# Recommendation tower in fp32: later weight split, dense input by dimension, dense products between quarter units

**Trace summary.** The page is one execution under the profiler, slowest core; times in us unless marked ns, Lnnn a source line. Parts: engine busy times, 40 slices in busy tenths (PEclk is TensorE's granted clock), DMA queues, the critical chain, the costliest instruction groups (busy, mean ns, idle before and its releaser), DMA issues.

```text
span 374.0 us, 14497 instructions
## 1 busy us (share of the span) xinstructions
PE 343.7 (92%) x6276; PEld 312.1 (83%) x6276; DVE 302.1 (81%) x935; ACT 177.6 (48%) x293; POOL 263.8 (71%) x276
## 2 busy tenths in 40 slices
PE   2798869999989999999999999899999999999957
PEld 1797758998789978999789977799789987999746
DVE  1889788997889959998799959899589968994461
ACT  5489882444434542544534542444523543354403
POOL 5888777777777777777777777777777777777200
PEclk9999969999999999999999999999999999999999
DMA  7997653243332433243332433133332332122100
GB/s 160 257 259 195 164 126 80 56 114 85 87 87 58 105 93 90 51 106 94 85 88 59 102 102 83 51 93 93 80 107 57 85 88 80 53 56 53 31 4 0
DMA packets 20391, 34.74 MB, mean 93 GB/s; under 512 B 7651, under 2 KB 10357, under 8 KB 20328
## 3 DMA queue, kind: packets, MB, share of 16 engines
q0 software_dynamic: 8704, 17.84, 21.5%
q1 hardware_dynamic: 11624, 15.98, 14.6%
HBM read 33.79 MB, written 0.01 MB: 90 GB/s over the span
## 4 chain that ended last, share of the span: by engine, by line
PE 76%; SPq 9%; DVE 5%; DMA 3%; ACT 3%; issue 3%; ACTq 0%
PE ps L798 17%; PE ps L744 17%; PE ps L745 15%; PE ps L781 13%; PE ps L766 9%; DVE pairs L641 4%; DMA w1p<-in_b 3%; SPq L332 3%; SPq L313 2%; SPq L338 2%; PE ps L792 2%; PE ps L832 2%; ACT X L387 1%; PE ps L846 1%; DVE pairs L655 1%
## 5 line engine op out<-in xcount | busy, mean ns | idle before, releaser
L379 POOL DMA_INDIRECT rows<-in_tbl,idx x272 | 263.6, 969 | 84.9 <-issue 80.5
L609 DVE TENSOR_SCALAR onehot<-ps 125x256 fp32r<-125x256 f32 x590 | 200.7, 416 | 0.2 <-DVEq L596 0.2
L744 PE MATMUL ps<-onehot,table_hi 125*128 125x256 f32 x608 | 159.4, 298 | 6.0 <-DVE onehot L609 4.2
L745 PE MATMUL ps<-onehot,table_lo 125*128 125x256 f32 x608 | 153.3, 288 | 0.0
L744 PEld LDWEIGHTS ps<-onehot,table_hi 125*128 125x128 f32 x608 | 118.9, 196 | 12.9 <-issue 11.7
L745 PEld LDWEIGHTS ps<-onehot,table_lo 125*128 125x128 f32 x608 | 119.5, 196 | 0.0
L451 ACT COPY X<-ps 128x256 f32<-128x256 f32 x72 | 48.5, 697 | 96.9 <-PE ps L745 64.3
L781 PE MATMUL ps<-X 128*32 128x26 f32 x4096 | 58.6, 195 | 9.0 <-issue 5.9
L781 PEld LDWEIGHTS ps<-X 128*32 128x32 f32 x4096 | 46.3, 111 | 24.3 <-issue 15.2
L570 DVE COPY X<-ps 128x512 f32<-128x512 f32 x28 | 33.5, 1196 | 39.4 <-PE ps L766 39.4
L387 ACT COPY X<-ps 128x384 f32<-128x384 f32 (+1 forms) x52 | 54.6, 1055 | 13.1 <-PE ps L766 12.7
(11 more groups left out here) (60 smaller groups left out, 296.2 us busy)
## 6 DMA issues: line engine op xcount, KB each, us to landing
ids_i<-in_ids_kept SPq DMA_DIRECT2D x31, 250.0 KB
rows<-in_tbl,idx POOLq DMA_INDIRECT x272
raw<-in_tbl SPq DMA_DIRECT2D x7, 448.0 KB
raw<-in_tbl SPq DMA_DIRECT2D x2, 560.0 KB
rows<-in_dense SPq DMA_DIRECT2D x16, 64.0 KB
w1d<-in_w SPq DMA_DIRECT2D x2, 256.0 KB, 10.5
w_raw<-in_w SPq DMA_DIRECT2D x1, 512.0 KB, 14.1
w1p<-in_w SPq DMA_DIRECT2D x2, 246.0 KB
```

Of the source, the lines that this page charges most:

```text
L379: nc.gpsimd.indirect_dma_start(out=rows[:, t % SLOTS, GATHERED.index(col), :], out_offset=None, in_=tables[col - 1], in_offset=bass.Indire ...
L609: nc.vector.tensor_scalar(onehot[0:ROWS_P, q % RING, :], ps[0:ROWS_P, ID_BANKS[i // 2 % 2], half], float(c), None, ALU.is_equal).then_inc( ...
L744: nc.tensor.matmul(selected(j), table_hi[0:ROWS_P, AT[f] + c, :], hot, start=c == 0, stop=False)
L745: nc.tensor.matmul(selected(j), table_lo[0:ROWS_P, AT[f] + c, :], hot, start=False, stop=c == last_c).then_inc(s_used, 1)
```

**Old kernel.**

| | us |
|---|---|
| time, median of 3 runs | 377.49 (375.5 to 379.32) |
| time of the profiled execution | 375.78 |
| its span in the profile | 374.0 |
| PE busy | 343.7 (92%) |
| DVE busy | 302.1 (81%) |
| ACT busy | 177.6 (48%) |
| POOL busy | 263.8 (71%) |

**Reference program.**

```python
e = jnp.stack([tbl_0[ids[:, 0]], ..., tbl_25[ids[:, 25]]], axis=1)           # 2048 x 26 x 128
combined = jnp.concatenate([dense[:, None, :], e], axis=1)                   # 2048 x 27 x 128
inter = jnp.einsum('bfd,bgd->bfg', combined, combined)
iu, ju = jnp.triu_indices(27, k=1)
z = jnp.concatenate([dense, inter[:, iu, ju]], axis=1)                       # 128 + 351 columns
h = jnp.concatenate([z, dense], axis=1)                                      # 607 columns
h = jnp.maximum(h @ W_top1 + b_top1, 0.0)                                    # 607 x 512
h = jnp.maximum(h @ W_top2 + b_top2, 0.0)                                    # 512 x 256
y = h @ W_top3                                                               # 256 x 1
```

**Modification.** The dense input comes to the kernel transposed, is loaded by blocks to a buffer of its own, and is copied to column 0 of X by ScalarE (dense_to_X); it is no longer transposed on TensorE, and the halves for layer 1 are taken from that buffer. In the first block both engines split the weights after the second tile's evictions, VectorE after two more lists of masks, and the weights are loaded behind one common wait. In the later blocks the dense halves are made earlier. In the last block the dense products of layer 1 stand between quarter units of the Gram matrix, where they stood behind them.

```diff
@@ -25,11 +25,11 @@
 RAW_PARTS = [(0, 112), (112, ROWS_P)]
 
 
-GROUPS = [[0, 6, 12, 18], [1, 5, 9, 13], [10, 15, 20], [11, 16, 21, 26], [22, 23, 24]]
+GROUPS = [[6, 12, 18], [1, 5, 9, 13], [10, 15, 20], [11, 16, 21, 26], [22, 23, 24]]
 NG = len(GROUPS)
 GATHERED = [col for group in GROUPS for col in group]
 NL = len(GATHERED)
-assert sorted(GATHERED + [1 + f for f in KEPT]) == list(range(FEATS))
+assert sorted([0] + GATHERED + [1 + f for f in KEPT]) == list(range(FEATS))
 
 GROUPS_DVE = [1, 3]
 SLOTS = 3
...
@@ -294,8 +295,8 @@
 
         @block.sync
         def _(sp):
-            def load_dense(t):
-                sp.dma_start(rows[:, t % SLOTS, 0, :], dense_v[t]).then_inc(s_dense[t % SLOTS], 16)
+            def load_dense(n):
+                sp.dma_start(dense_sb[:, n % 2, :], dense_T_v[n]).then_inc(s_dense[n % 2], 16)
 
             def load_ids(k):
                 sp.dma_start(ids_i[0:ROWS_P, k % ID_BUFS, :],
@@ -324,33 +325,26 @@
             sp.dma_start(ident[:, :], identity).then_inc(s_ident, 16)
             for i in range(2, NS):
                 load_raw(i)
-            sp.wait_ge(s_pick_r, 1)
             load_dense(1)
             for k in range(PE_PAIRS, PE_PAIRS + ID_BUFS):
                 load_ids(k)
             sp.dma_start(w3_sb[:, :], w3).then_inc(s_bias, 16)
             sp.dma_start(b2_sb[:, :], b2).then_inc(s_bias, 16)
-            sp.wait_ge(s_lo, tables_under(w1d_at, 8 * HID1))
+            sp.wait_ge(s_lo, tables_under(w1d_at, WEIGHTS_END - w1d_at))
             sp.dma_start(w1d[:, 0, :], w1[0:P, :]).then_inc(s_w1d, 16)
             sp.dma_start(w1d[:, 1, :], w1[P + PAIR_ROWS:, :]).then_inc(s_w1d, 16)
-            sp.wait_ge(s_lo, tables_under(w1p_at, 4 * NK * HID1))
             for k, (_, n, row) in enumerate(K1):
                 sp.dma_start(w1p[0:n, k, :], w1[P + row:P + row + n, :]).then_inc(s_w, 16)
             sp.dma_start(w1p[BIAS_ROW:BIAS_ROW + 1, NK - 1, :], b1).then_inc(s_w, 16)
-            sp.wait_ge(s_lo, tables_under(w2_at, 4 * M1 * HID2))
             sp.dma_start(w2_raw[:, :, :], w2.rearrange("(m p) n -> p m n", p=P)).then_inc(s_w2, 16)
-            sp.wait_ge(s_idp_pe, PE_PAIRS)
-            load_dense(2)
             for n in range(BLOCKS):
                 pair0, pair1 = first_pair(n), first_pair(n + 1)
                 more_ids(pair0, pair0 + 2)
-                for t in (2 * n, 2 * n + 1):
-                    if t + SLOTS < TILES:
-                        sp.wait_ge(s_tr, tile_groups(t, 0))
-                        load_dense(t + SLOTS)
-                    if t % 2 == 0:
-                        more_ids(pair0 + 2, pair1 - 1)
-                more_ids(max(pair0 + 2, pair1 - 1), pair1)
+                more_ids(pair0 + 2, pair1)
+                if n + 2 < BLOCKS:
+
+                    sp.wait_ge(s_dT_lo, n + 1)
+                    load_dense(n + 2)
                 if n >= 1:
                     sp.wait_ge(s_y, n)
                     sp.dma_start(out_v[n - 1], y[:, (n - 1) % 2]).then_inc(s_out[(n - 1) % 2], 16)
...
@@ -447,7 +440,6 @@
                 act.wait_ge(s_used, chunk_number(i + 1 + (j == 0), 0))
                 if j == 0 and n >= 1:
                     act.wait_ge(s_gram, UNITS * n)
-                    act.wait_ge(s_dT_lo, n)
                 nc.scalar.copy(X[:, :, 1 + KEPT[j]], selected(j)).then_inc(s_sel_out, 1)
 
             def groups_out(t, *groups):
@@ -457,12 +449,15 @@
                     act.wait_ge(s_tr, tile_groups(t, g))
                     group_out(copy, t, g).then_inc(s_tr_act, 1)
 
+            def dense_to_X(n):
+
+                act.wait_ge(s_dense[n % 2], 16 * (n // 2 + 1))
+                nc.scalar.copy(X[:, :, 0], dense_sb[:, n % 2, :])
+
             def dense_T_out(n):
-
-                act.wait_ge(s_tr_act, moved_act(2 * n + 1, 0))
                 if n >= 1:
                     act.wait_ge(s_m1, M1 * n)
-                nc.scalar.copy(dense_T_hi[:, :], X[:, :, 0]).then_inc(s_dT_hi, 1)
+                nc.scalar.copy(dense_T_hi[:, :], dense_sb[:, n % 2, :]).then_inc(s_dT_hi, 1)
 
             def pairs_T_out(n):
                 for k, (_, rows_k, _) in enumerate(K1):
@@ -514,12 +509,14 @@
                         select_out(0, j)
                         if j + 2 < NS:
                             last_masks(j + 2)
+                        if j == 3:
+                            dense_to_X(0)
                         if 3 <= j < 3 + NG:
                             groups_out(0, j - 3)
                     row_numbers(PE_PAIRS)
                     row_numbers(PE_PAIRS + 1)
+                    groups_out(1, 0, 1, 2, 3, 4)
                     split_weights()
-                    groups_out(1, 0, 1, 2, 3, 4)
                     dense_T_out(0)
                 else:
                     row_numbers(pair)
@@ -543,6 +540,8 @@
                     h1_out(n - 1, 3, M1_BANKS[3])
                     if not odd:
                         row_numbers(pair + 2)
+                    dense_to_X(n)
+                    dense_T_out(n)
                     groups_out(2 * n, 2)
                     select_out(n, 8)
                     if odd and pair + 3 < PAIRS:
@@ -556,7 +555,6 @@
                     if odd and pair + 4 < PAIRS:
                         row_numbers(pair + 4)
                     y_out(n - 1)
-                    dense_T_out(n)
             pairs_T_out(BLOCKS - 1)
             for m in range(M1):
                 h1_out(BLOCKS - 1, m, LAST_M1_BANKS[m])
...
@@ -689,20 +687,19 @@
                 if n:
                     h1_rest(n - 1, 3, M1_BANKS[3])
                     groups_out(2 * n, 3)
+                masks(n, NS + 1)
+                if n:
+                    dense_T_rest(n)
+                    groups_out(2 * n + 1, 1, 3)
+                masks(n, NS + 2)
                 if n == 0:
                     split_weights()
-                masks(n, NS + 1)
-                if n:
-                    groups_out(2 * n + 1, 1, 3)
-                masks(n, NS + 2)
-                if n == BLOCKS - 1:
-                    for i in range(COLS):
-                        last_fold(0, i)
-                dense_T_rest(n)
+                    dense_T_rest(n)
                 masks(n, NS + 3)
                 masks(n, NS + 4)
-            for i in range(COLS):
-                last_fold(1, i)
+            for t in range(2):
+                for i in range(COLS):
+                    last_fold(t, i)
             pairs_T_rest(BLOCKS - 1)
             for m in range(M1):
                 h1_rest(BLOCKS - 1, m, LAST_M1_BANKS[m])
...
@@ -833,12 +827,11 @@
                                             h2[:, k, :], start=k == 0, stop=k == M2 - 1)
                 last.then_inc(s_m3, 1)
 
-            def last_dense(n, m0, m1):
+            def last_dense(n, m):
                 pe.wait_ge(s_dT_lo, n + 1)
-                for m in range(m0, m1):
-                    cols = slice(m * P, (m + 1) * P)
-                    products(ps[:, LAST_M1_BANKS[m], 0:BLOCK], w1s_hi[:, cols], w1s_lo[:, cols],
-                             dense_T_hi[:, :], dense_T_lo[:, :], True, False)
+                cols = slice(m * P, (m + 1) * P)
+                products(ps[:, LAST_M1_BANKS[m], 0:BLOCK], w1s_hi[:, cols], w1s_lo[:, cols],
+                         dense_T_hi[:, :], dense_T_lo[:, :], True, False)
 
             def last_layer1(n):
                 def product(m, k, w, x, stop=False):
@@ -932,20 +925,31 @@
                 if more:
                     select(n + 1, 0, 0, 2)
                 wait_in_X(t + 1)
+
                 gram(n, 2, 0)
                 if more:
                     select(n + 1, 0, 1, 2)
+                else:
+                    last_dense(n, 0)
                 gram(n, 2, 1)
                 if more:
                     select(n + 1, 1, 0, 2)
+                else:
+                    last_dense(n, 1)
                 gram(n, 2, 2)
                 if more:
                     select(n + 1, 1, 1, 2)
+                else:
+                    last_dense(n, 3)
                 gram(n, 2, 3)
-                for q in range(4):
+                gram(n, 3, 0)
+                if not more:
+
+                    pe.wait_ge(s_y, n)
+                    last_dense(n, 2)
+                for q in range(1, 4):
                     gram(n, 3, q)
             last = BLOCKS - 1
-            last_dense(last, 0, M1)
             pair_transposes(last)
             last_layer1(last)
             last_layer2(last)
@@ -983,7 +987,7 @@
     ids = _np.asarray(inputs["ids"])
     out = nc.dram_tensor("out", (BATCH, 1), _mybir.dt.float32, kind="ExternalOutput").ap()
     dlrm_kernel(
-        nc, dram("dense", inputs["r_dense_features"]), dram("ids", ids),
+        nc, dram("dense_T", _np.asarray(inputs["r_dense_features"]).T), dram("ids", ids),
         dram("ids_kept", ids[:, KEPT].reshape(BLOCKS, BLOCK, NS).transpose(0, 2, 1).reshape(-1)), [dram(n, inputs[n]) for n in _TABLES],
```

(18 more changed lines are left out.)

**Estimate beforehand.** TensorE was taken to set the pace, except in the first block. Terms 0.7 + 1.0 - 1.6 + 0.5 + 0.9 gave +1.5 us, taken as +1.0 us because stalls may move: 378.5 us, range 374 to 381.5 us.

**Effect.** The kernel now needs 0.53% more time.

| | before | after |
|---|---|---|
| time, median (range), us | 377.55 (375.5 to 380.37) | 379.88 (377.72 to 382.45) |
| ratio to the kernel before | | 1.0053, 95% interval 1.0028 to 1.0079 |
| time of the profiled execution, us | 375.78 | 380.34 |
| its span, us | 374.0 | 378.5 |

The change makes the kernel slower by half a per cent, about 2.0 us (0.0053 x 377.55). The two profiled executions differ by more, 4.6 us (380.34 - 375.78), so no single pair of traces gives the size of the change.

The account below looks back on a forecast made before the run.

Parts of the forecast that it names:

- The mechanism in the first block: First block: moving the split removes TensorE's 2.63 us wait, but VectorE, with 0.94 us to spare, uses it up: +0.7 us.
- the cost in the last block: Last block: twelve dense products, 1.42 us, delay VectorE's folds, less what they hide of an issue stall: +0.9 us.
- the gain in the full blocks: Two dense transposes fewer per block, 2 x 0.11 us, save 1.6 us over seven blocks.
- The wait for ScalarE: First block: TensorE's third group of transposes waits 2.63 us for ScalarE's weight split; moving the split takes that away.
- The landing of the gather: First block: second tile's last gather is issued until 51.15 us, so its last transposes hardly run before some 52.5 us.
- the chain that the prediction named: First block, VectorE: weight split 5.26 us, dense rest 0.6 us, 16 masks 5.39 us; folds start about 65.3 us, before 64.65 us.
- The fall of the clock in the first block: TensorE idles some 3 us before the pair transposes; a clock fall would cost 2 us, half counted: +1 us.
- the sum of the two terms: First block: +0.7 us for VectorE's later folds and +1.0 us for a possible clock fall.
- ScalarE's two new copies: Copies ahead of the even tile's third group cost up to 0.3 us in some blocks: +0.5 us.

**Why the prediction was right, and where a step of it missed.**

The change was forecast to cost 1 us, 378.5 us, within a range of 374 to 381.5 us; the terms themselves added up to 1.5 us. The changed kernel took 379.88 us, ratio 1.0053, about 2.0 us more than before. The way and the size hold. The mechanism in the first block holds too, while the cost in the last block and the gain in the full blocks were both put too low, and it is luck that these two misses took each other off.

**What made the kernel slower.** Two costs outweigh one gain. The first cost is the place of the weight split: moved alone, on the kernel before, it made the time 380.11 us, ratio 1.0057 (1.0025 to 1.0089), 2.2 us. The second is the place of the dense products in the last block: with them alone put back behind the last quarter, the changed kernel took 377.37 us, ratio 0.9993, where the changed kernel has 1.0053; 0.6%, or 2.3 us. The gain is the dense input laid out by dimension, with ratio 0.9974 (0.9936 to 1.0013) when it stood alone.

Each part can be read from more than one pair of kernels, and the readings differ by more than a microsecond. Moving the split cost 2.2 us on the kernel before, 1.0 us with the rest of the change in place (1.0053 against 1.0026) and 0.7 us with the new layout only (0.9993 against 0.9974). The products between the quarters cost 2.3 us with the split moved and 2.0 us with it in its old place (1.0026 against 0.9974). The layout gained 1.0 us on the kernel before (0.9974) and 2.4 us with the split moved (1.0057 against 0.9993). The means, 1.3 + 2.15 - 1.7, give 1.8 us, against the measured 2.0 us. The signs of the two costs are shown, each by one comparison clear of noise; the split's size is known to about a microsecond, and the layout's gain rests on differences near the noise and on the traces below.

**The wait for ScalarE is not worth its 2.63 us.** In the kernel before, TensorE waited 2.63 us for ScalarE, which was splitting weights. The prediction said that moving the split takes this wait away and that little is won, because the second tile's last gather is issued until about 51 us. So it was. The last transposes stood at 54.54 us before and at 54.46 us after; TensorE waited for gathered rows instead, 2.64 and 2.69 us. Over all eight traces the later split brought them forward a little: to 54.0 us in the mean (53.33 to 54.57 us, five traces) from 54.75 us (54.21 to 55.51 us, three traces). VectorE lost more than that: its first folds went from 65.0 to 66.6 us in the mean, and the pair transposes behind them from 69.1 us (68.53 to 69.97 us) to 70.6 us (69.86 to 71.05 us), 1.5 us later. So the old place was nearly free, and the new one cost about 1.5 us.

**The landing of the gather was mis-sized.** "Can hardly run before some 52.5 us" was 54.46 us: from the end of the last gather's issue at 50.48 us it took 3.98 us until its rows were transposed. In the four other traces with the split moved it took 3.0 to 4.7 us. The Trainium skill, page "DMA: Bandwidth & Descriptors", section "🔬 Anatomy of one DMA — SWDGE (gpsimd) path", gives about 2.0 us as the fixed cost of a transfer on this path; an estimate from that figure puts the rows near 52.5 us (50.48 + 2.0). The traces have one and a half times to more than twice that, and the measurement decides. With it the split started at 56.08 us, where about 54 us had been forecast, and the chain that the prediction named, casts, low halves, 16 masks, folds, ran as told: the folds came 2.3 us later in this pair of traces, where 0.7 us had been forecast.

**The fall of the clock in the first block was half right.** The prediction counted 1 us, half of 2 us, for a second fall in front of the pair transposes, where it put 3 us of idle TensorE. In the changed kernel's trace TensorE was idle there for 1.37 us, and the clock was 1.00 in the 2 us behind it; with the products put back alone it was idle for 2.22 us, and the clock was 0.50 for part of the next block, which took 44.4 us where the other kernels' took 42.7 to 43.2 us. The first fall, around the waits at 50 to 54 us, came in every one of the traces. So the sum of the two terms, 1.7 us, is near the 1.5 us of the traces and the 0.7 to 2.2 us of the times, with more delay and less clock in it.

**The full blocks gained more than forecast, and mostly in one place.** 1.6 us were counted for the transposes and 0.5 us taken off for ScalarE's two new copies ahead of the even tile's third group: 1.1 us over seven blocks. The traces show 2.1 us over five (210.5 us for 212.6 us), but 1.9 us of it in a single one, in which both traces of kernels that transpose the dense input have a stall in instruction issue (1.48 and 1.18 us) and five of the six of kernels with the new layout have none. The other four blocks gave 0.3 us together. How much of the gain is the transposes, and how much a stall that came to lie elsewhere, is not shown. The copies cost TensorE nothing that the traces show: its waits for ScalarE's evictions sum to 1.5 us in the changed kernel, where the kernel before had 2.0 us of them beside the one of 2.63 us (4.6 - 2.63).

**The last block's term was the step that failed in size.** The prediction took the twelve products at their price in a row, 1.42 us, less what they hide of a stall in instruction issue (idle time of TensorE for which the trace shows nothing that it waits for): 0.9 us. Between quarters they cost more: a quarter and three products repeat every 0.93 us, while 32 Gram instructions alone take 0.35 us (213 in 2.31 us in the kernel before), so three products cost 0.58 us there and twelve 2.3 us. The traces agree once the stalls are taken off: from the seventh block's pair transposes to the last ones TensorE took 35.7 to 36.2 us with the products behind (four traces) and 38.3 to 38.5 us with them between (four traces), 2.3 us more. How much of a stall they hide is not steady. The stalls in that stretch were 2.15, 2.15, 2.43 and 4.44 us with the products behind, and 0.65, 1.07, 2.03 and 2.11 us with them between. Behind the quarters the products had cost nothing, since VectorE folds for 3.5 us and TensorE has to wait for it.

**What stays open** is how often the clock falls in the last block, and why. In the traces it was 0.50 for part of the 36 products (5.41 to 6.07 us) in the changed kernel, with the products put back, with the split put back, with both put back and with twelve more products added behind the last quarter. It was 1.00 there in the kernel before, in the kernel before with the split moved, and in the changed kernel with 27 more products filling the idle time behind the last quarter (4.54 us), though with the split moved alone it had been 0.50 just ahead, from 361 to 363 us. So the clock falls with the products in either place. Where it falls it costs about 1.6 us of the trace; filling the idle time kept it at 1.00, but the time of that kernel, ratio 1.0043 (1.0011 to 1.0076), can't be told from the changed kernel's. The stalls in instruction issue, up to 4.44 us in one last block, have no cause shown here either.

**What to carry to other kernels.**

A wait that names one engine as its releaser can have a second one standing right behind it. Before work is moved out of the way, look up when the next input lands, counting from the issue's end to first use in a trace; if it lands at about the same time as before, the moved work was nearly free where it was and will cost on the engine that has to do it later. Work that a consumer doesn't need belongs behind the last thing that it does need: the twelve products were free while VectorE folded and cost 2 us ahead of it, where a few long instructions between many short ones cost more than their own price in a row. A gain seen between two traces should be looked up block by block: 1.9 of 2.1 us lay in one block here, beside a stall that the forecast had not counted.

**What the runs showed of the hardware.**

- Rows of a gather were used 3.98 us after the end of its issue (50.48 to 54.46 us), in a stretch where the DMA engines' busy share was 0.32; in four other traces of the same place it was 2.98 to 4.65 us.
- Three fp32r products of 256 columns cost 0.36 us in a row (12 in 1.42 us) and 0.58 us between quarters of 32 short fp32 instructions.
- With the products put back, TensorE was idle for 2.00 us in front of the last pair transposes and worked again from 362.92 us; the clock was 1.00 from 363 to 364 us, 0.83 in the next microsecond and 0.50 from 365 to 368 us. It fell after the work had begun again.
- TensorE stood in stalls of instruction issue for 0.65 to 4.44 us between the seventh block's pair transposes and the last ones, in the eight traces.
